# Late x groups convolved from PSUM, one diagonal for B and C, step-size groups of 2, 2, 4, 4, z gated at steps 3 to 5

## The chip, the cores and the metric

The kernel runs on all 8 cores of one Trainium2 chip: two dies, cores 0 to 3 and 4 to 7. Each core has TensorE (PE), VectorE (DVE), ScalarE (ACT), GpSimd (POOL) and SyncE (SP, which here only issues DMAs), each with its own queue of instructions that it takes in order; semaphores order the engines among each other. The metric is the device time of the slowest core in microseconds (us). The batch of 64 images is split into 8 images a core; the weights are the same for all. No core waits for another.

## What is computed

The reference passes x (64 x 2048 x 24 x 12) through four layers. The lines below are the reference's; the group normalisation ahead of each layer and the residual sum behind it are told in words, as the kernel has them.

```
tok = pooled(x) @ pe_w + pe_b                      # 9 tokens an image, 768 wide
h = layernorm(tok) * ln_g + ln_b
xs, z = split(h @ in_w)                            # 1536 each
xc = silu(conv3(xs) + conv_b)                      # along the 9 tokens, channel by channel
dbc = xc @ xproj_w                                 # 48 ranks, 16 B, 16 C
delta = softplus(d_r @ dtproj_w + dtproj_b)
dA = exp(delta[..., None] * A); dBu = delta[..., None] * Bp[:, :, None, :] * xc[..., None]
s = dA_i * s + dBu_i;  y = einsum('bdn,bn->bd', s, C_i)      # scan over the 9 tokens
y = (y + xc * D_param) * silu(z)
out = y @ out_w                                    # resized bilinearly from 3 x 3 to 24 x 12
```

## The kernel before, in words

There are three phases. `statistics` reads the 8 images of the core and takes their pooled sums and moments. `layers` runs the four layers on these small quantities (72 tokens a core: 8 images x 9). `apply` reads x again, adds the resized result and writes it out. The change touches `layers` alone, and the constants.

**Tiles.** Of the 1536 inner channels, 128 lie on the partitions: 12 tiles of 128 x 72. States are 16 to a channel, so that the recurrence of one tile is an array of 128 x 1152 (16 x 72).

**Projection and convolution.** TensorE makes the x half of the in-projection in seven groups `XG` of two tiles or one (line 92), each into one of three PSUM banks (`mm`, `bank`, `free`), in order with the other users of these banks. The products are taken from `raw_h`, tokens that are not yet normalised, with two extra columns; VectorE (`conv`, line 1077) copies these two columns for ScalarE (`sides`, from which `shifts` makes a shift), multiplies by the inverse deviation (line 1117), adds the shift (line 1122) and then convolves a tile with three instructions (lines 1093, 1098, 1103) into `us`. ScalarE makes the sigmoid of it in three functions (`conv_sig`) and VectorE multiplies (`conv_gate`, line 1135), in four groups `CONV`. GpSimd makes the normalised tokens `hid` beside it; only the gate products (z half of the in-projection) use them.

**z.** The 72 gate products go to the accumulator banks `acc[0..2]` and are spread over six places of TensorE's queue (`FILL`), to fill its gaps. ScalarE makes their sigmoid (`z_sig`) after the factors of steps `Z_STEP`, VectorE multiplies (`z_gate`) at steps `Z_TAKEN`. The output products use the same banks, so TensorE waits at line 770 for all three z groups before the first of them.

**B, C and step sizes.** The x-projection gives `dbc` (ranks, B, C by 72 tokens), copied by ScalarE at line 896. To spread B and C over all 128 partitions, VectorE makes a diagonal form of each (`diagonal`, line 1205; B in two halves, C in one piece) and TensorE multiplies with ones (`spread_b` into `mm`, `spread_c` into the two side banks, from which ScalarE copies to `c_wide` in `c_states`). The step sizes go by three groups of four tiles (`DTG`): TensorE's products into a side bank, `step_bias` on VectorE, three functions on ScalarE (`step_sizes`, lines 859 to 861), `step_size` on VectorE (line 1154).

**Recurrence.** For each of the 12 tiles (steps m): ScalarE makes the factors dA, in 16 instructions (line 886), or, for tiles 0 to 2 (`BULK`), in one (line 881) behind a VectorE multiply (`exponents`, line 1165); VectorE weighs the step (line 1168), makes the inputs (line 1178), scans (line 1202); GpSimd multiplies the states by C (line 945); VectorE sums over the states one step later (line 1182), adds the skip (line 1188) and gates (line 1193). The scan overwrites the states, so it waits for GpSimd. TensorE multiplies each gated tile with the output weights (line 681), 4 products a tile.

**Order.** All queues are written out by hand. On ScalarE, a step is: factors of tile m, then (m = 0) the C copies, then `step_sizes` of a group where its step has come, then `z_sig`. On VectorE: scan m, inputs m+1, state sum m-1, `step_bias`, `step_size`, `z_gate`, skip m-1, weigh m+2, gate m-1. At the end of a layer ScalarE copies the sums, TensorE turns them (line 781) and VectorE adds them (line 965), after which the next layer's group normalisation starts.

**Weights** come in units of 768 KB into a ring of 15 (36 units a layer: 8 for the patch embedding, 12 in-projection, 16 output). SP issues each load when TensorE has used what stood in its place.

## Time and profile before

| | |
|---|---|
| time, median of 3 runs | 785.8 us (785.73 to 786.77) |
| profiled execution | 785.52 us, its span 783.7 us (core 7, the slowest of 778.0 to 783.7) |
| TensorE | 591.4 us busy (75%), 3176 products; weight loads 418.5 us |
| VectorE | 606.7 us busy (77%), 1155 instructions |
| ScalarE | 295.0 us busy (38%), 876 |
| GpSimd | 151.5 us busy (19%), 90 |
| DMA | 175.05 MB, mean 223 GB/s |
| output products (line 681) | 384 records, 191.3 us busy, 59.0 us idle before them |
| scan (line 1202) | 48 times 2551 ns |
| factors (line 886) | 576 times 334 ns from start to end, overlapping |

The profile is of one execution, and busy shares are means over stages that have different limits; a stage is read from its timeline. A timeline row merges neighbours of one kind: start in us from the span's start, duration in us, engine, line of the code, operation, result and operands, how many, and in brackets how long the engine was idle before it and what ended the idle time. Instructions on an engine overlap a little, so a row's end may lie behind the next row's start. The granted clock of TensorE is a share of its full 2.4 GHz; 0.50 is 1.2 GHz.

### The profile page before, as it was taken

How to read it: one execution, taken by the hardware profiler on the slowest of the kernel's cores; microseconds unless marked ns; L12 is line 12 of the kernel's file. 1: busy time of each engine (PE TensorE's matmuls, PEld its weight loads, DVE VectorE, ACT ScalarE, POOL GpSimd, SP SyncE). 2: the span in 40 equal slices, each digit the busy share in tenths (PEclk: the TensorE clock that was granted, in tenths of full speed). 3: DMA queues.
4: the chain of work that ended last, by engine and by line, in shares of the span. 5: the costliest groups of instructions: out<-in, count | busy, mean ns of one | idle time of the engine just before them, and what ended most of it. 6: DMA issues, size and time to landing. Idle time of an engine off the chain costs nothing. (4 is left out here: it accounts for less than half of the span.)

```text
span 783.7 us, 9214 instructions; the slowest of 8 cores (778.0 to 783.7 us)
## 1 busy us (share of the span) xinstructions
PE 591.4 (75%) x3176; PEld 418.5 (53%) x3176; DVE 606.7 (77%) x1155; ACT 295.0 (38%) x876; POOL 151.5 (19%) x90
## 2 busy tenths in 40 slices
PE   3999008997597899939798999797899979672330
PEld 2777008996122699833248998322799763131100
DVE  1699993689998537899964688998547799958991
ACT  2676001145862203576520145862205377510000
POOL 0000010203444002144410203444002144410000
PEclk9999557999788799968988995899799669985555
DMA  9999904775285578536775862585488334769999
GB/s 269 340 333 338 340 27 121 269 237 201 76 277 173 165 249 276 167 115 204 242 240 154 268 227 81 165 277 175 164 288 271 115 122 158 244 196 321 377 354 318
DMA packets 31646, 175.05 MB, mean 223 GB/s; under 512 B 2864, under 2 KB 2992, under 8 KB 30576
## 3 DMA queue, kind: packets, MB, share of 16 engines
q1 hardware_dynamic: 27376, 155.60, 60.9%
q10 hardware_dynamic: 4224, 18.87, 6.7%
q8 instruction: 25, 0.41, 0.2%
q14 instruction: 21, 0.17, 0.1%
HBM read 155.59 MB, written 18.87 MB: 223 GB/s over the span
## 5 line engine op out<-in xcount | busy, mean ns | idle before, releaser
L681 PE MATMUL acc<-big,ys 128*72 128x512 f32 x384 | 191.3, 658 | 59.0 <-DVE zs L1140 34.5
L945 POOL TENSOR_TENSOR weighed<-st,c_wide 128x1152 f32<-128x1152 f32 x48 | 129.7, 2702 | 246.4 <-DVE st L1202 193.2
L681 PEld LDWEIGHTS acc<-big,ys 128*72 128x72 f32 x384 | 58.4, 157 | 189.0 <-issue 112.5
L886 ACT ACTIVATE dA<-delta,neg_a 128x64 f32<-128x64 f32 x576 | 140.3, 334 | 34.2 <-DVE delta L1154 18.8
L1202 DVE TENSOR_TENSOR_SCAN st<-dA,drive 128x1152 f32<-128x1152 f32 x48 | 122.5, 2551 | 6.1 <-POOL weighed L945 5.3
L630 PE MATMUL mm<-pn,big 128*128 128x96 f32 x768 | 97.6, 296 | 10.4 <-DVE pn L1027 10.4
L630 PEld LDWEIGHTS mm<-pn,big 128*128 128x128 f32 x768 | 97.0, 212 | 11.2 <-issue 11.2
L668 PE MATMUL acc<-hid,big 128*128 128x96 f32 x576 | 86.0, 318 | 0.0
L668 PEld LDWEIGHTS acc<-hid,big 128*128 128x128 f32 x576 | 82.7, 231 | 1.7 <-issue 0.8
L328 PE MATMUL sums<-big,con 128*128 128x288 f32 x256 | 63.8, 413 | 13.1 <-DMA big<-x_dram 13.1
L652 PE MATMUL mm<-raw_h,big 128*128 128x96 f32 x576 | 65.4, 275 | 0.0
L652 PEld LDWEIGHTS mm<-raw_h,big 128*128 128x128 f32 x576 | 65.0, 192 | 0.0
L1178 DVE TENSOR_TENSOR drive<-mm,step 128x1152 f32<-128x1152 f32 x48 | 64.1, 1335 | 0.9 <-DVE step L1168 0.5
L1182 DVE TENSOR_REDUCE ys<-weighed 128x72 f32<-128x1152 f32 x48 | 64.4, 1342 | 0.0
L328 PEld LDWEIGHTS sums<-big,con 128*128 128x128 f32 x256 | 49.5, 194 | 26.9 <-issue 13.0
L1054 DVE TENSOR_TENSOR sig<-mm,con 128x72 f32<-128x72 f32 x24 | 4.5, 228 | 55.7 <-PE mm L630 55.7
L818 ACT ACTIVATE ln_var<-misc 128x72 f32<-128x72 f32 x4 | 0.9, 232 | 115.9 <-PE misc L639 115.9
L724 PE MATMUL misc<-esum_m,con 128*128 128x96 f32 x32 | 9.2, 394 | 44.2 <-DVE esum_m L1042 44.2
L1338 PE MATMUL ap_acc<-spread_b,turned 27*128 27x288 bf16 x128 | 13.5, 417 | 35.2 <-DVE big L1378 22.4
L930 POOL TENSOR_TENSOR tok<-tok,mean_t 128x216 f32<-128x216 f32 x8 | 5.1, 640 | 175.2 <-DVE mean_t L1075 175.2
L342 ACT ACTIVATE junk<-big 128x2304 bf16<-128x2304 f32 x16 | 33.9, 2121 | 11.2 <-DMA big<-x_dram 10.9
L911 ACT ACTIVATE drive<-acc 72x512 f32<-72x512 f32 x16 | 9.5, 593 | 64.9 <-PE acc L681 64.9
(166 smaller groups left out, 682.9 us busy)
## 6 DMA issues: line engine op xcount, KB each, us to landing
big<-outw_dram SPq DMA_DIRECT2D x64, 768.0 KB, 5.8
big<-inp_dram SPq DMA_DIRECT2D x48, 768.0 KB, 5.5
big<-x_dram SPq DMA_DIRECT2D x13, 2304.0 KB, 18.8
big<-pe_dram SPq DMA_DIRECT2D x32, 768.0 KB, 5.9
out_dram<-big ACTq DMA_DIRECT2D x5, 2304.0 KB, 11.2
xa_more<-x_dram SPq DMA_DIRECT2D x3, 2304.0 KB, 22.0
out_dram<-xa_more ACTq DMA_DIRECT2D x3, 2304.0 KB, 16.0
xpw<-xp_dram SPq DMA_DIRECT2D x4, 576.0 KB, 8.3
```

The costliest lines, as they stand in the source:

```text
L328: ins = pe.matmul(sums[:, i % 2, c, 0:JC * 6 * W], con[:, C_ID:C_ID + P], v[:, c, :, k, :], start=(k == 0), stop=(k == 3))
L342: act.activation(junk[:], slot(big, i % SLOTS)[:, n * half:(n + 1) * half], ACT.Square, accum_out=sumsq[:, i, n:n + 1]).then_inc(x_squared, 1)
L630: ins = pe.matmul(dst[:, i * TP:(i + 1) * TP], w, rhs(i, j), start=(j == 0), stop=(j == ksteps - 1))
L652: ins = pe.matmul(dst[:, (i - lo) * TP:(i - lo + 1) * TP], w, raw_h[:, j, :], start=(i == lo and j == 0), stop=(j == KH - 1), skip_group_c ...
L668: ins = pe.matmul(acc[:, m // ZG, at:at + TP], w, hid[:, j, :], start=(j == 0), stop=(j == KH - 1))
L681: ins = pe.matmul(acc[0:TOK, c, :], ys[:, m, :], w, start=(m == 0), stop=(m == KI - 1))
L886: ins = act.activation(dA[:, n % 2, s, :].rearrange("p (b t) -> p b t", t=T)[:, :, 1:T], d, func, bias=bias, scale=neg_a[:, l, a:a + 1])
L945: pool.tensor_tensor(weighed[:, m % 2].rearrange("p t n -> p n t"), st[:], c_wide[:], ALU.mult).then_inc(weighted, 1)
L1178: dve.tensor_tensor(drive[:, m % 2], b_wide, w, ALU.mult).then_inc(driven, 1)
L1182: dve.tensor_reduce(ys[:, m, :], weighed[:, m % 2], AX.X, ALU.add).then_inc(summed, 1)
L1202: dve.tensor_tensor_scan(st[:].rearrange("p n k -> p (n k)"), dA[:, n % 2].rearrange("p n k -> p (n k)"), drive[:, m % 2].rearrange("p n k ...
L1338: ins = pe.matmul(half[:, i, 0:PIX], turned[rows, g, j * P:(j + 1) * P], spread_b[rows, :], start=True, stop=True)
```

## The change

- `LATE = 4`: x groups 4 to 6 (tiles 8 to 11) are multiplied from `hid` in place of `raw_h`, and VectorE convolves them straight from their PSUM bank; the copy of the two columns, the multiply, the shift and the add go for them. Such a bank is released when its convolve is done (`released`). The convolve of group 3 stands directly behind its add. The conv gates move: gates 0 and 1 behind convolve 4 and 5, the last two at the end.
- One diagonal for B and C together (`C_DIAG`), in two halves, in `weighed[1]`; TensorE picks B or C by a matrix of ones over the right 16 rows (`C_PICK`). The first two spreads of C stand directly behind those of B, the third behind 4 gate products.
- Step sizes in four groups of 2, 2, 4 and 4 tiles. Groups 0 and 1 are done on TensorE, ScalarE and (their bias) VectorE ahead of the first factors. On ScalarE groups 2 and 3 stand behind the factors of tiles 1 and 5; their bias on VectorE at steps 1 and 2, their `step_size` at steps 2 and 6. The steps are weighed a group at a time.
- `BULK = 12`: only tile 0 has bulk factors, for 12 of its 16 states; the other 4 and all other tiles go one instruction a state.
- `FILL` puts 13 gate products ahead of the third C spread in place of 34 ahead of the first. z is taken at steps 3, 4, 5 in place of 1, 2, 3; the gates of tiles 0 to 2 are done together at step 3.
- ScalarE no longer waits for the cleared buffers ahead of layer 0.

```diff
-C_ID, C_BLK, C_ONE, C_ONES = 0, P, 2 * P, 3 * P
+C_ID, C_BLK, C_ONE = 0, P, 2 * P
+C_PICK = C_TURN + TOK
+C_DIAG = C_PICK + 2 * P
...
-DTG = ((0, 4), (4, 8), (8, 12))
+LATE = 4
+DTG = ((0, 2), (2, 4), (4, 8), (8, 12))
-BULK = (0, 1, 2)
-FILL = ((0, 16), (16, 19), (19, 23), (23, 34), (34, 48), (48, 72))
-Z_STEP = (0, 1, 3)
-Z_TAKEN = (1, 2, 3)
+BULK = 12
+FILL = ((0, 4), (4, 7), (7, 9), (9, 13), (13, 48), (48, 72))
+Z_STEP = (2, 3, 4)
+Z_TAKEN = (3, 4, 5)
...
-    step = sb("step", [P, 2, TOK], F32)
+    step = sig
-    diag = [st[R_BC:DBC].rearrange("p n t -> p (n t)"), weighed[R_BC:DBC, 0].rearrange("p t n -> p (t n)")]
+    diag = weighed[R_BC:DBC, 1].rearrange("p t n -> p (t n)")
-    side_order = [("dt", 0), ("c", 0), ("c", 1), ("c", 2), ("dt", 1), ("dt", 2)]
+    side_uses = ([("dt", 0), ("c", 0), ("c", 2), ("dt", 3)], [("dt", 1), ("c", 1), ("dt", 2)])
...
+    def released(l, *e):
+        if from_psum(e):
+            return x_convolved, l * KI + XG[e[1]][1]
+        k = place[e] % NB
+        counted = [n for n in range(k, len(order), NB) if not from_psum(order[n])]
+        return mm_free[k], l * len(counted) + counted.index(place[e]) + 1
...
                 lo, hi = XG[g]
+                src = hid if g >= LATE else raw_h
+                if g == LATE:
+                    for n in range(len(HG)):
+                        pe.wait_ge(h_ready[n], l + 1)
...
                 step_sizes(l, 0)
+                pe.wait_ge(mean_ready, l + 1)
+                step_sizes(l, 1)
                 for k in range(NB):
                     spread_b(l, k)
+                spread_c(l, 0)
+                spread_c(l, 1)
                 gates(l, *FILL[3])
-                pe.wait_ge(mean_ready, l + 1)
-                for q in range(NB):
-                    spread_c(l, q)
+                spread_c(l, 2)
+                step_sizes(l, 2)
                 gates(l, *FILL[4])
-                for g in range(1, groups):
-                    step_sizes(l, g)
+                step_sizes(l, 3)
                 gates(l, *FILL[5])
...
-                for s in range(STATE):
+                for s in range(BULK if m == 0 else 0, STATE):
...
+                if m == 0:
+                    act.wait_ge(arg_ready, l + 1)
+                    f = dA[:, n % 2, 0:BULK].rearrange("p n (b t) -> p (n b) t", t=T)[:, :, 1:T]
+                    ins = act.activation(f, f, func, bias=bias)
...
                 step_sizes(l, 0)
+                step_sizes(l, 1)
                 for m in range(KI):
                     factors(l, m)
                     if m == 0:
                         c_states(l)
-                    for g in range(1, groups):
-                        if m == DTG[g][0] - 2:
+                    for g in range(2, groups):
+                        if m == DTG[g][0] - 3:
                             step_sizes(l, g)
...
+                g = LATE - 1
+                convolve(g, [xn[:, g % 2, i, :] for i in range(XG[g][1] - XG[g][0])])
+                for g in range(LATE, len(XG)):
+                    dve.wait_ge(mm_done, made(l, "xs", g))
+                    convolve(g, [tiles(l, "xs", g)[:, i, :] for i in range(XG[g][1] - XG[g][0])])
+                    if g - LATE < len(CONV) - 2:
+                        conv_gate(l, g - LATE)
...
+            def weigh_steps(l, g):
+                some = slice(*DTG[g])
+                dve.tensor_tensor(step[:, some, :], delta[:, some, :], us[:, some, 0:TOK], ALU.mult).then_inc(stepped, 1)
...
+                diagonal(0, STATE // 2)
                 step_bias(l, 0)
-                diagonal(l, 1, 0, STATE, diag_c)
+                step_bias(l, 1)
+                diagonal(STATE // 2, STATE)
                 step_size(l, 0)
-                exponents(l, 0)
+                exponents(l)
+                weigh_steps(l, 0)
                 dve.wait_ge(b_done, NB * (l + 1))
                 inputs(l, 0)
                 for m in range(KI):
                     scan(l, m)
-                    if m == 0 and 1 in BULK:
-                        exponents(l, 1)
                     if m < KI - 1:
                         inputs(l, m + 1)
+                    if m == 0:
+                        step_size(l, 1)
+                        weigh_steps(l, 1)
                     if m:
                         state_sum(l, m - 1)
-                    if m == 1:
-                        for g in range(1, groups):
+                    for g in range(2, groups):
+                        if m == g - 1:
                             step_bias(l, g)
-                    for g in range(1, groups):
                         if m == DTG[g][0] - 2:
                             step_size(l, g)
+                            weigh_steps(l, g)
...
+                    if m >= Z_TAKEN[0]:
+                        for k in range(0 if m == Z_TAKEN[0] else m - 1, m):
+                            gate(l, k, skipped)
```

## Rows read from the trace of the kernel before

**Rows 1.** Timeline of VectorE, layer 1: start us, us, engine, line, operation, count
```profile
307.32 0.30 DVE L1122 TENSOR_TENSOR xn<-xn,shift 128x144 f32<-128x144 f32 x1
...
308.83 0.53 DVE L1093 TENSOR_SCALAR us<-xn,vec 128x72 f32<-128x72 f32 x2
...
310.06 0.30 DVE L1122 TENSOR_TENSOR xn<-xn,shift 128x144 f32<-128x144 f32 x1
...
316.24 0.23 DVE L1135 TENSOR_TENSOR us<-us,sig 128x72 f32<-128x72 f32 x1 [0.63 <-ACT sig L846]
317.62 1.42 DVE L1208 TENSOR_TENSOR st<-dbc,con 32x576 f32<-32x576 f32 x2 [1.15 <-ACT dbc L896]
...
321.24 0.46 DVE L1154 SCALAR_TENSOR_TENSOR delta<-delta,sig 128x288 f32<-128x288 f32 x1
...
324.64 2.55 DVE L1202 TENSOR_TENSOR_SCAN st<-dA,drive 128x1152 f32<-128x1152 f32 x1
...
331.96 2.55 DVE L1202 TENSOR_TENSOR_SCAN st<-dA,drive 128x1152 f32<-128x1152 f32 x1
...
336.93 0.45 DVE L1148 TENSOR_TENSOR delta<-acc,vec 128x288 f32<-128x288 f32 x1
```

**Rows 2.** Timeline of TensorE, same stretch (each product counts twice)
```profile
297.06 13.98 PE L652 MATMUL mm<-raw_h,big 128*128 128x96 f32 x124
310.88 3.74 PE L668 MATMUL acc<-hid,big 128*128 128x96 f32 x32
314.45 2.03 PE L753 MATMUL mm<-us,xpw 128*96 128x96 f32 x22
...
317.00 0.33 PE L753 MATMUL mm<-us,xpw 128*96 128x96 f32 x2
```

**Rows 3.** Timeline of VectorE, two scans of the steady part, layer 1
```profile
374.40 2.55 DVE L1202 TENSOR_TENSOR_SCAN st<-dA,drive 128x1152 f32<-128x1152 f32 x1
...
380.04 2.55 DVE L1202 TENSOR_TENSOR_SCAN st<-dA,drive 128x1152 f32<-128x1152 f32 x1
```

**Rows 4.** Timeline of TensorE, output products of layers 1 and 2
```profile
350.56 27.86 PE L681 MATMUL acc<-big,ys 128*72 128x512 f32 x56 [11.90 <-DVE zs L1140]
...
397.06 7.09 PE L681 MATMUL acc<-big,ys 128*72 128x512 f32 x16 [0.25 <-DVE ys L1193]
...
497.14 27.85 PE L681 MATMUL acc<-big,ys 128*72 128x512 f32 x56 [4.59 <-DVE zs L1140]
...
543.63 7.09 PE L681 MATMUL acc<-big,ys 128*72 128x512 f32 x16 [0.26 <-DVE ys L1193]
```

**Rows 5.** Timeline of VectorE, first two scans of layer 2
```profile
468.95 2.55 DVE L1202 TENSOR_TENSOR_SCAN st<-dA,drive 128x1152 f32<-128x1152 f32 x1
...
477.79 2.56 DVE L1202 TENSOR_TENSOR_SCAN st<-dA,drive 128x1152 f32<-128x1152 f32 x1 [2.63 <-POOL weighed L945]
```

**Rows 6.** Timeline of GpSimd, layer 1
```profile
334.58 2.65 POOL L945 TENSOR_TENSOR weighed<-st,c_wide 128x1152 f32<-128x1152 f32 x1 [3.77 <-DVE st L1202]
```

**Rows 7.** Timeline of ScalarE, layer 1
```profile
337.41 0.44 ACT L859 ACTIVATE sig<-delta 128x288 f32<-128x288 f32 x1 [3.88 <-DVE delta L1148]
...
338.71 3.92 ACT L886 ACTIVATE dA<-delta,neg_a 128x64 f32<-128x64 f32 x16
```

**Rows 8.** Waits of 258 to 400 us: waiting for, us in total, times, longest
```profile
ACT sig L859 <- DVE delta L1148: 6.1, 2, 3.9
```

**Rows 9.** Windows, cores 7 and 0: us, TensorE busy, granted clock, DMA, GB/s
```profile
350.00:352.00 2.00, 1.44 (x2) 0.50 0.00 0
354.00:356.00 2.00, 2.00 (x6) 1.00 0.00 0
366.00:368.00 2.00, 2.00 (x5) 0.81 1.15 338
476.00:478.00 2.00, 2.00 (x11) 0.50 0.88 280
...
371.00:374.00 3.00, 3.00 (x7) 0.81 0.74 246
```

More of the change, by code:

```diff
@@ L74 @@
 NV = V_A + KI * STATE
-C_ID, C_BLK, C_ONE, C_ONES = 0, P, 2 * P, 3 * P
-C_RS, C_PS, C_LE, C_EN, C_EV, C_IE = (4 * P + T * n for n in range(6))
-C_TURN = 4 * P + 6 * T
-NC = C_TURN + TOK
+C_ID, C_BLK, C_ONE = 0, P, 2 * P
+C_RS, C_PS, C_LE, C_EN, C_EV, C_IE = (3 * P + T * n for n in range(6))
+C_TURN = 3 * P + 6 * T
+C_PICK = C_TURN + TOK
+C_DIAG = C_PICK + 2 * P
+NC = C_DIAG + STATE
 R_BC = 64
@@ L143, in constants @@
     con[0:TOK, C_TURN:C_TURN + TOK] = np.kron(np.eye(B), np.kron(u, u)).T
+    for k in range(2):
+        mine = slice(R_BC + k * STATE, R_BC + (k + 1) * STATE)
+        con[mine, C_PICK + k * P:C_PICK + (k + 1) * P] = 1.0
+        con[mine, C_DIAG:C_DIAG + STATE] = np.eye(STATE)
     spread = np.zeros((P, PIX), np.float32)
@@ L533, in bank, with from_psum @@
     def bank(l, *e):
-        n = l * len(order) + place[e]
-        return n % NB, n // NB
+        return place[e] % NB
+    def from_psum(e):
+        return e[0] == "xs" and e[1] >= LATE
+    def released(l, *e):
[4 more added lines that the diff above has]
+        return mm_free[k], l * len(counted) + counted.index(place[e]) + 1
     def freed(eng, l, *e):
-        k, use = bank(l, *e)
-        eng.wait_ge(mm_free[k], use + 1)
+        eng.wait_ge(*released(l, *e))
     pe_ends = {hi * CJ // WT - 1: g for g, (_, hi) in enumerate(PEG) if hi * CJ % WT == 0}
@@ L564, in tiles @@
     def tiles(l, *e):
[L566 removed]
+        return mm[:, bank(l, *e), :][:, 0:512 // TP * TP].rearrange("p (n t) -> p n t", t=TP)[:, :, 0:TOK]
     def gates_of(g):
@@ L601, in _ @@
             blk, one = con[:, C_BLK:C_BLK + P], con[:, C_ONE:C_ONE + P]
-            ones = con[R_BC:DBC, C_ONES:C_ONES + P]
+            pick = [con[R_BC:DBC, C_PICK + k * P:C_PICK + (k + 1) * P] for k in range(2)]
             pe.wait_ge(zeroed, 1)
@@ L617, in free @@
             def free(l, *e):
-                k, use = bank(l, *e)
-                if use:
-                    pe.wait_ge(mm_free[k], use)
-                return mm[:, k, :]
+                n = place[e]
+                if n >= NB:
+                    freed(pe, l, *order[n - NB])
+                elif l:
+                    pe.wait_ge(driven, l * KI)
+                return mm[:, n % NB, :]
             def products(l, e, first, n, ksteps, rhs):
@@ L660, in gates @@
                     pe.wait_ge(out_read, l)
-                if lo == 0:
-                    for g in range(len(HG)):
-                        pe.wait_ge(h_ready[g], l + 1)
                 for i in range(lo, hi):
@@ L710, in spread_c @@
                 dst, done = side_place(l, "c", q)
-                pe.wait_ge(diag_c, l + 1)
-                pe.matmul(dst[:, 0:hi - lo], ones, diag[1][:, lo:hi], start=True, stop=True).then_inc(done, 1)
+                pe.matmul(dst[:, 0:hi - lo], pick[1], diag[:, lo:hi], start=True, stop=True).then_inc(done, 1)
             for l in range(LAYERS):
@@ L831, in shifts @@
                     ins.then_inc(shift_ready, 1)
-                    for c in range(len(CONV) - 2):
-                        if g and CONV[c][1] == XG[g - 1][0]:
-                            conv_sig(l, c)
-                for c in range(len(CONV) - 2, len(CONV)):
+                    if g == LATE - 1:
+                        conv_sig(l, 0)
+                for c in range(1, len(CONV)):
                     conv_sig(l, c)
@@ L1080, in conv, with convolve @@
                 dve.tensor_tensor(mean_rstd[:], mean_t[:], rstd_t[:], ALU.mult).then_inc(mean_scaled, 1)
-                def convolve(g):
+                def convolve(g, x):
                     lo, hi = XG[g]
-                    x = [xn[:, g % 2, i - lo, :] for i in range(lo, hi)]
                     u = [us[:, i, 0:TOK] for i in range(lo, hi)]
@@ L1104, in convolve @@
                                                  ).then_inc(x_convolved, 1)
-                late = len(XG) - 2
-                for g, (lo, hi) in enumerate(XG):
-                    n, k = hi - lo, bank(l, "xs", g)[0]
+                for g, (lo, hi) in enumerate(XG[:LATE]):
+                    n, k = hi - lo, bank(l, "xs", g)
                     two = mm[:, k, 0:n * TP].rearrange("p (n t) -> p n t", t=TP)
@@ L1175, in inputs @@
                     dve.wait_ge(scanned, n - 1)
-                dve.wait_ge(stepped, n + 1)
-                w = step[:, m % 2, :].unsqueeze(1).broadcast_to([P, STATE, TOK])
+                dve.wait_ge(stepped, l * groups + [hi > m for _, hi in DTG].index(True) + 1)
+                w = step[:, m, :].unsqueeze(1).broadcast_to([P, STATE, TOK])
                 dve.tensor_tensor(drive[:, m % 2], b_wide, w, ALU.mult).then_inc(driven, 1)
@@ L1213, in recurrence @@
             def recurrence(l):
                 freed(dve, l, "xp", 0)
-                for half in range(2):
-                    diagonal(l, 0, half * STATE // 2, (half + 1) * STATE // 2, diag_b)
+                diagonal(0, STATE // 2)
                 step_bias(l, 0)
-                diagonal(l, 1, 0, STATE, diag_c)
+                step_bias(l, 1)
+                diagonal(STATE // 2, STATE)
                 step_size(l, 0)
-                exponents(l, 0)
-                weigh_step(l, 0)
+                exponents(l)
```

80 lines of the change are left out of this document (28 added, 52 removed).

## The prediction, made before the changed kernel was run

> **What bounds the kernel now.** I read the busy shares first: TensorE 75% and VectorE 77%, so neither is the bound alone. The timelines of both engines over one layer say which of them ends each stretch; all four layers have one pattern. In the convolution VectorE hardly idles; TensorE has its own queue of in-projection, gate and x-projection products, of which the last comes 0.5 us after it could have (gate multiply done at 316.47, last x-projection product at 317.00) [rows 1, 2]. From 317.62 to the first scan at 324.64 is one chain of VectorE and ScalarE, 7.02 us [rows 1]. Then come twelve steps, 5.64 us each in the steady part, bound by VectorE [rows 3]. TensorE starts on the output products only when all three z groups are gated (one wait ahead of the loop at line 770): 350.56 and 497.14 in layers 1 and 2, which is 25.92 and 28.19 us behind the first scan [rows 1, 4, 5]. It ends them at 404.15 and 550.72, 79.51 and 81.77 us behind the first scan, and the next layer waits for that end. So a layer is: up to the first scan; from it to the z groups (mean 27.1); from there to the end of the products (mean 53.6).
>
> In that last part TensorE has slack now: 7 of the 12 tiles go in 27.86 us without a gap, and the last two start with VectorE's tenth gate and take 7.09 us [rows 4]. VectorE, not TensorE, paces it.
>
> **Part 1, the late x groups: −2.6 us a layer.** Groups 4 to 6 (tiles 8 to 11) come from the normalised `hid` and lose copy, multiply, shift and add. A two-tile convolve is 1.23 us from 308.83 to the add at 310.06 [rows 1]; a one-tile one I take as 0.9. The add of group 3 starts at 307.32 and lasts 0.30, so: convolve(3) 307.65 to 308.9, convolve(4) to 310.1, gate 0 (0.37) to 310.5, convolve(5) to 311.4, gate 1 to 311.8, convolve(6) to 312.7, then gates 2 and 3, each behind three ScalarE functions, ready at about 313.2 and 314.0. Before, the last one was done at 316.47: −2.5 us. TensorE, which ended this stretch, must follow: its 72 in-projection products end at about 311.0 (16 gate products start at 310.88 and take until 314.45, 0.22 each); with 4 instead of 16 the x-projection starts 2.7 earlier, and its last tile at 314.43 instead of 317.00 [rows 2]. That is −2.57, and VectorE's gate 3 at 314.0 is just ahead of it. The new wait for `hid` (GpSimd has it 5 us behind the LayerNorm) is met before TensorE is through the 48 products ahead of group 4; a bank is now held until its convolve is done, but the x-projection needs it at 311.8 and has it at 310.1. Both cost nothing; without this cover each would cost at most the 2.6 won.
>
> VectorE: DVE Perf Modes, Why PSUM operands drop a tier, in the Trainium skill, says that an operand in PSUM takes the fp32 tensor_scalar out of its double-rate mode. By it the four multiplies from PSUM would cost some 0.04 us each more, 0.15 us a layer; no row shows this form.
>
> **Part 2, from dbc to the first scan: −1.9 us a layer.** Before: 7.02. After, from the start of the first diagonal (D): half diagonal 0.68; bias of 2 tiles 0.7 to 1.0, of the next 2 from 1.2 to 1.4; second half to 2.1; ScalarE's three functions on 144 columns, 0.36 each, from 1.06 to 2.15; step size to 2.5; exponents on 12 of 16 states 0.9; the weighing of two tiles 0.35; inputs from 3.75 to 5.1 (1.3); scan. ScalarE: the second group's three functions to 3.2, four factors 1.0, bulk exp 0.85, to 5.05: a tie. First scan at D+5.12, so −1.90. What goes is the 1.35 us diagonal of C, a second weighing and half of the step size. Bounds: −1.2 (all of ScalarE's instructions at their old widths) to −2.3.
>
> **Part 3, the steps up to the z groups: +14 us, of which 5 are a new stall.** Counted from the first scan. The first step gets shorter: two bulk exponents go, but scan 1 may not overwrite the states before GpSimd has read them (2.65 us from 2.6 [rows 6]), and the second group's step size (VectorE, held back by it) comes behind: scan 1 at 5.9 where it was at 7.32.
> Then ScalarE. Its queue at m=1 is: 16 factors of tile 1, **step_sizes of group 2**, 16 factors of tile 2. The step sizes wait for `step_bias(2)`, which VectorE issues in step 1 behind scan, inputs and state sum, 4.97 us behind the scan (336.93 against 331.96 in rows 1): at 5.9+4.97 = 10.9. From that bias to the end of 16 factors the trace shows 336.93 to 342.63: 5.70 [rows 1, 7]. So tile 2's factors are ready at 16.6, where VectorE is free for scan 2 at 11.6: it stands still for 5.0 us. The same wait exists in the kernel before (ScalarE waits there 6.1 us in two places [rows 8]), but one step later and ahead of tile 3, where tile 2's factors were one bulk instruction and there was room; the bulk instructions were the cover.
> From scan 2 at 16.65: step 2 is 5.64 plus the bias of group 3, a step size and a weighing of 288 columns, 6.65; step 3 has a z gate and three gates, 6.2; step 4 has a z gate, 5.9; scan 5 at 35.4, and the last z gate 4.98+0.45 behind: z is ready at 40.9. ScalarE holds that pace (it is at tile 5's factors by 32.4). In layers 0 and 1 it was 25.9, in 2 and 3 about 28 because scan 1 waited 2.63 us for GpSimd [rows 5], for TensorE's half clock (0.50) made the C spreads late [rows 9]. The spreads of C now stand ahead of most gate products, which takes that wait away; where the clock falls within the spreads, up to 2.5 us of it stay, because ScalarE's copies stand ahead of tile 1's factors. I take 1.0, bounds 0 and 2.5: z ready at 41.9.
>
> **Part 4, from z to the end of the products.** TensorE now has all 12 tiles before it, and VectorE (scan 11 at 70.5, tenth gate at 76.2) would allow an end at 76.2+7.1 = 83.3. TensorE from 41.9: 7 tiles 27.86, as before without a gap, which contains a start at half clock (1.2 GHz; 0.50 at 350) and a stretch at a granted 0.81 (366); then 5 more tiles at 7.09/2 = 3.55: 17.7. Together 45.6 with one such stretch. On core 7 it ended after some 10 us, on core 0 it still held at 371 to 374 [rows 9]; with 18 us more of dense products I add 0.9, half of a second one. 46.5, so the end is at 88.4. Bounds: 44 (12 tiles at 3.55 and 1.7 for the start at half clock, none at 0.81) and 52 (8 us for the first 1.9 tiles, the other 10.1 at 3.55/0.81 = 4.4). The weights keep up: a tile takes 1.33 units of 768 KB, one in 2.7 us or 295 GB/s, and the queue moved 338 GB/s in such a stretch [rows 9]; 15 of the 16 units are in the ring before the first product, as the last gate products free them at about 15 us (half clock: 30) behind the first scan. SP's next loads then follow the products, and TensorE needs them only in the next layer.
>
> The Trainium skill (TensorE: Matmul & The Clock Gate, The HAM clock gate) says that a current limiter holds a die at 13/16 of its clock while dense products load it on three cores or more. The 0.81 of the trace is that level, but on core 7 it was given back under load; the rule held to its word is rival 1.
>
> **The sum**, a layer: first scan −2.57−1.90 = −4.5; end of the products against first scan 88.4−80.6 = +7.8; together +3.3. The next layer's head and the last stage are unchanged and follow the end. Four layers: +13.2 on the profiled execution's 785.5 (span 783.7), the same on the median of 785.8: **799 us**. Moved z gates, gates batched at step 3, the larger constants (one load beside x) and the wait for `cleared` taken from ScalarE cost nothing: VectorE's count stays, ScalarE's first square waits for VectorE at the same time.
>
> **Rivals.**
> 1. The clock stays at 0.81 until the last product: 52 instead of 46.5, +5.5 a layer more, +35 in all: 821. For it: core 0; against: core 7 in the same layer. 0.1.
> 2. On the other side: ScalarE's stall doesn't arise, that is, tile 2's factors are not late behind group 2's step sizes. z would be ready at 36.9, the end at 83.4: +2.8−4.5 = −1.7 a layer, 779; at full clock throughout even 769. It decides from where factors of tile 2 are ready by 11.6. Against it stands the order of ScalarE's queue, which the code fixes. Some of the same effect comes if TensorE's products run faster than counted. 0.15 in all for faster.
> 3. The stall is there, but TensorE keeps full clock, with no loss in the spreads: 40.9+44 = 84.9, +4.3−4.5: no change, 785. The 0.81 of rows 9 speaks against it. 0.07.
> 4. My case, with its own range of 788 to 812: 0.68.
>
> Range: 784 to 812; above it rival 1, below it most of rival 2. A measurement of this kernel tells 0.2% (1.6 us) from no change. Faster 0.15, same 0.07, slower 0.78.
>
> **What would show it.** Right: x-projection's last product 2.5 us earlier against the LayerNorm; dbc to first scan 5.1; VectorE idle about 5 us ahead of scan 2 in each layer, ended by ScalarE's factors (line of `factors`), and ScalarE waiting for delta ahead of it; products starting 40 to 42 us behind the first scan with hardly a gap between tiles until the end. Wrong: no idle ahead of scan 2, or products that again wait for VectorE's gates in the last tiles, or 12 tiles in under 44 us.

## The result, and the profile after

The changed kernel takes 817.0 us (median of four executions: 816.2, 816.6, 817.5 and 849.8) against 785.9 us (785.7 to 786.8) of the kernel before on the same chip: 1.039 times as long, with a 95% interval of 1.038 to 1.041. The forecast was 799 us, with a range of 784 to 812. In some executions one die takes over 1% longer than the other at a lower clock; the ratios here rest on the others, and since e10 and e12 below had only one such undisturbed execution each and e14 none, their medians stand alone and carry no verdict.

The page of after, from its head, its groups and its table of cores (the third line is the granted clock in 40 slices):

```profile
span 815.7 us, 9235 instructions; the slowest of 8 cores (807.0 to 815.7 us)
PE 598.9 (73%) x3176; PEld 419.5 (51%) x3176; DVE 586.2 (72%) x1083; ACT 315.4 (39%) x1008; POOL 149.3 (18%) x90
PEclk9999557979588699777888979588799677885555
L700 PE MATMUL acc<-big,ys 128*72 128x512 f32 x384 | 196.4, 682 | 82.6 <-DVE zs L1156 82.6
die 0 (median of its cores): 815.4 us, clock 0.791
die 1 (median of its cores): 807.5 us, clock 0.796
```

VectorE lost 20 us of work (606.7 before), and TensorE stands idle for 82.6 us ahead of output products, all of it for the z groups, in place of 59.0 us, of which 34.5 were for z and the rest mostly lay between tiles. The slowest core used to be core 7 (783.7 us; core 3 had 778.0). Now it is core 3, and the dies differ by 8 us.

Timeline of VectorE, core 3, layer 1 [answers to rows 1, 5]:

```profile
324.00 0.75 DVE L1224 TENSOR_TENSOR weighed<-dbc,con 32x576 f32<-32x576 f32 x1 [1.18 <-ACT dbc L911]
...
329.41 2.56 DVE L1219 TENSOR_TENSOR_SCAN st<-dA,drive 128x1152 f32<-128x1152 f32 x1
...
337.14 2.56 DVE L1219 TENSOR_TENSOR_SCAN st<-dA,drive 128x1152 f32<-128x1152 f32 x1 [0.87 <-ACT dA L898]
...
342.12 0.45 DVE L1164 TENSOR_TENSOR delta<-misc,vec 128x288 f32<-128x288 f32 x1
347.91 2.56 DVE L1219 TENSOR_TENSOR_SCAN st<-dA,drive 128x1152 f32<-128x1152 f32 x1 [5.14 <-issue]
...
371.52 0.45 DVE L1156 TENSOR_TENSOR zs<-zs,acc 128x288 f32<-128x288 f32 x1
```

The scans stand at 329.41, 337.14 and 347.91. Ahead of the third VectorE does nothing for 5.14 us. The row puts that down to "issue", to no semaphore; what ends then is on ScalarE (same core and stretch) [answers to rows 7, 8]:

```profile
306.12 0.23 ACT L837 ACTIVATE ln_var<-misc 128x72 f32<-128x72 f32 x1 [30.10 <-PE misc L657]
...
330.29 0.60 ACT L884 ACTIVATE c_wide<-misc 128x512 f32<-128x512 f32 x1 [1.00 <-PE misc L730]
332.96 0.28 ACT L884 ACTIVATE c_wide<-acc 128x128 f32<-128x128 f32 x1 [2.08 <-PE acc L730]
333.14 3.92 ACT L898 ACTIVATE dA<-delta,neg_a 128x64 f32<-128x64 f32 x16
342.61 0.44 ACT L876 ACTIVATE sig<-delta 128x288 f32<-128x288 f32 x1 [5.55 <-DVE delta L1164]
...
343.91 3.92 ACT L898 ACTIVATE dA<-delta,neg_a 128x64 f32<-128x64 f32 x16
```

ScalarE stands 5.55 us for VectorE's bias (342.12), makes group 2's step sizes, and tile 2's factors end at 343.91 + 3.92 = 347.83, just ahead of the scan. The row of 332.96 shows another wait: 2.08 us for the last spread of C, with tile 1's factors queued behind it.

Timeline of TensorE [rows 2, 4], then its granted clock in windows of that core [rows 9; us, busy, clock, DMA share, GB/s]:

```profile
323.37 0.33 PE L770 MATMUL mm<-us,xpw 128*96 128x96 f32 x2
...
330.18 2.02 PE L687 MATMUL acc<-hid,big 128*128 128x96 f32 x8
332.14 0.79 PE L730 MATMUL acc<-weighed,con 32*128 32x128 f32 x2
...
372.02 49.13 PE L700 MATMUL acc<-big,ys 128*72 128x512 f32 x96 [20.64 <-DVE zs L1156]
```

```profile
373.00:376.00 3.00, 3.00 (x5) 0.50 0.00 0
379.00:382.00 3.00, 3.00 (x9) 1.00 0.66 248
388.00:391.00 3.00, 3.00 (x7) 0.81 1.00 283
400.00:403.00 3.00, 3.00 (x8) 1.00 0.78 248
409.00:412.00 3.00, 3.00 (x7) 0.81 0.84 260
```

All 12 tiles are one row of 49.13 us without a gap: TensorE is now the bound from 372.02 on. It begins at half clock, gets full clock, falls to 0.81 (from about 383 to 398), has full clock again for about 5 us and is at 0.81 once more until about 418: 30 us of 0.81 in 49.

### The profile page after: what moved, and what is told of

It reads as the page before. It is cut to its first block and busy times, and to the rows that moved or that the text cites. A ratio compares the mean times of both kernels' runs of the same rounds, so it can differ in the third digit from the quotient of the medians.

```text
span 815.7 us, 9235 instructions; the slowest of 8 cores (807.0 to 815.7 us)
## 1 busy us (share of the span) xinstructions
PE 598.9 (73%) x3176; PEld 419.5 (51%) x3176; DVE 586.2 (72%) x1083; ACT 315.4 (39%) x1008; POOL 149.3 (18%) x90
## 5 line engine op out<-in xcount | busy, mean ns | idle before, releaser
L700 PE MATMUL acc<-big,ys 128*72 128x512 f32 x384 | 196.4, 682 | 82.6 <-DVE zs L1156 82.6
L898 ACT ACTIVATE dA<-delta,neg_a 128x64 f32<-128x64 f32 x720 | 176.3, 333 | 36.7 <-DVE delta L1170 19.7
L961 POOL TENSOR_TENSOR weighed<-st,c_wide 128x1152 f32<-128x1152 f32 x48 | 127.6, 2658 | 254.2 <-DVE st L1219 166.6
L700 PEld LDWEIGHTS acc<-big,ys 128*72 128x72 f32 x384 | 62.2, 163 | 213.8 <-issue 130.2
L1219 DVE TENSOR_TENSOR_SCAN st<-dA,drive 128x1152 f32<-128x1152 f32 x48 | 122.6, 2553 | 34.4 <-issue 20.8
L687 PEld LDWEIGHTS acc<-hid,big 128*128 128x128 f32 x576 | 77.1, 218 | 7.1 <-issue 6.7
L687 PE MATMUL acc<-hid,big 128*128 128x96 f32 x576 | 80.4, 304 | 0.0
L1195 DVE TENSOR_TENSOR drive<-mm,sig 128x1152 f32<-128x1152 f32 x48 | 64.1, 1335 | 1.5 <-PE mm L725 1.2
L674 PE MATMUL mm<-raw_h,big 128*128 128x96 f32 x384 | 44.0, 275 | 0.0
L674 PEld LDWEIGHTS mm<-raw_h,big 128*128 128x128 f32 x384 | 43.6, 192 | 0.0
## 6 DMA issues: line engine op xcount, KB each, us to landing
xa_more<-x_dram SPq DMA_DIRECT2D x3, 2304.0 KB, 19.7
out_dram<-xa_more ACTq DMA_DIRECT2D x3, 2304.0 KB, 16.7
```

The costliest lines, as they stand in the source:

```text
L674: ins = pe.matmul(dst[:, (i - lo) * TP:(i - lo + 1) * TP], w, src[:, j, :], start=(i == lo and j == 0), stop=(j == KH - 1), skip_group_che ...
L687: ins = pe.matmul(acc[:, m // ZG, at:at + TP], w, hid[:, j, :], start=(j == 0), stop=(j == KH - 1))
L700: ins = pe.matmul(acc[0:TOK, c, :], ys[:, m, :], w, start=(m == 0), stop=(m == KI - 1))
L898: ins = act.activation(dA[:, n % 2, s, :].rearrange("p (b t) -> p b t", t=T)[:, :, 1:T], d, func, bias=bias, scale=neg_a[:, l, a:a + 1])
L961: pool.tensor_tensor(weighed[:, m % 2].rearrange("p t n -> p n t"), st[:], c_wide[:], ALU.mult).then_inc(weighted, 1)
L1195: dve.tensor_tensor(drive[:, m % 2], b_wide, w, ALU.mult).then_inc(driven, 1)
```

## The experiments

The experiments ran in four groups, each on a chip of its own. The kernel before was timed beside each: 787.0 us on the first chip, 813.7, 813.4 and 813.8 on the others. Which chip the prediction and the result were measured on is not on record; it is called the prediction's chip. Each chip was used once, so what differs between two of them may also be the hour. For that reason ratios (this kernel to the kernel before, with a 95% interval in brackets) are compared within one chip. Times counted from a layer's first scan are written with a plus: +37.7 is 37.7 us behind it.

### First chip: the stall, the place of z, the data (before: 787.0 us)

**e1: group 2's and 3's step sizes one step later on ScalarE.**

```diff
-                        if m == DTG[g][0] - 3:
+                        if m == DTG[g][0] - 2:
                             step_sizes(l, g)
```

> The changed kernel, with step sizes of groups 2 and 3 one step later on ScalarE (behind the factors of tiles 2 and 6), so that they no longer stand ahead of tile 2's factors. Theory (ScalarE's stall delays z, and the end of the output products is the start at z plus a fixed 48 us): scan 2 comes 5.6 us behind scan 1 in place of 10.8, z is ready at 38 in place of 43 us behind the first scan, products still take 47 to 49 us; -5 us a layer, 797 us. Rival (the products are bound by something else than their start, such as their weights or a clock that falls lower the earlier they start): the idle time ahead of scan 2 goes, but the products end where they did, 815 to 818 us.

Measured: 774.1 us, 0.984 [0.982, 0.985]. Timeline of VectorE, the second and third scan of layer 1:

```profile
325.90 2.56 DVE L1219 TENSOR_TENSOR_SCAN st<-dA,drive 128x1152 f32<-128x1152 f32 x1 [3.38 <-ACT dA L898]
...
331.45 2.55 DVE L1219 TENSOR_TENSOR_SCAN st<-dA,drive 128x1152 f32<-128x1152 f32 x1
```

The idle time ahead of scan 2 is gone (5.55 us behind scan 1 in place of 10.8). z is ready at +37.2 to +38.4, and the products start with it. The changed order of ScalarE is the cause of the stall. The kernel came out 23 us faster than expected. Nearly all of that is the clock on this chip: no core showed 0.81 in the output products, which take 42.8 to 44.5 us here and not 47 to 49, and e4 below shows the changed kernel itself at 794.9 us in place of 817.

**e2: e1 and z one step earlier.**

```diff
-Z_STEP = (2, 3, 4)
-Z_TAKEN = (3, 4, 5)
+Z_STEP = (1, 2, 3)
+Z_TAKEN = (2, 3, 4)
```

> As e1, and z one step earlier (sigmoids behind the factors of tiles 1, 2, 3, gating at steps 2, 3, 4). Theory: z ready at 33 us behind the first scan (ScalarE may wait 1 to 2 us for gate products), products end at about 82; -10 us a layer against the changed kernel, 777 to 780 us, under the kernel before. Rival (ScalarE now waits for TensorE's gate products ahead of tile 2's factors and gives the gain back): 790 to 797 us.

Measured: 782.3 us, 0.994 [0.992, 0.996], 8 us slower than e1. Its ScalarE, then its TensorE, in layer 1:

```profile
330.20 0.41 ACT L868 ACTIVATE zs<-acc 128x288 f32<-128x288 f32 x1 [2.79 <-PE acc L687]
...
331.47 3.92 ACT L898 ACTIVATE dA<-delta,neg_a 128x64 f32<-128x64 f32 x16
```

```profile
354.27 33.32 PE L700 MATMUL acc<-big,ys 128*72 128x512 f32 x72 [11.53 <-DVE zs L1156]
389.58 3.65 PE L700 MATMUL acc<-big,ys 128*72 128x512 f32 x8 [1.99 <-DVE ys L1210]
395.56 8.78 PE L700 MATMUL acc<-big,ys 128*72 128x512 f32 x16 [2.32 <-DVE ys L1210]
```

The rival's mechanism is what happened, though 782.3 us lies above the range of the theory (777 to 780) and below the rival's (790 to 797), both of which were written without this chip's full clock. The sigmoid of z now waits 2.79 us for the gate products, and tile 2's factors stand behind it, so that scan 2 comes at +15.3 to +16.7. The products start earlier (+35), but VectorE's gates pace them again, and between the tiles TensorE idles.

**e3: the kernel before with z late alone**, and the gates of tiles 0 to 2 together at step 3.

```diff
-Z_STEP = (0, 1, 3)
-Z_TAKEN = (1, 2, 3)
+Z_STEP = (2, 3, 4)
+Z_TAKEN = (3, 4, 5)
...
-                    if m:
-                        gate(l, m - 1, skipped)
+                    if m >= Z_TAKEN[0]:
+                        for k in range(0 if m == Z_TAKEN[0] else m - 1, m):
+                            gate(l, k, skipped)
```

> The kernel before with one part of the change alone: z sigmoids and gating at steps 2, 3, 4 and 3, 4, 5, the gates of tiles 0 to 2 done together at step 3. Theory: z is ready at 37.5 in place of 26 to 28 us behind the first scan, the twelve tiles then go without a gap in 47 to 49 us and end at 86 in place of 80; +6 us a layer, 810 us. Rival (the slack of 2 us a tile in TensorE's last tiles covers the later start): 786 to 789 us.

Measured: 788.4 us, 1.002 [1.001, 1.003], as the rival said. On the slowest core the products start at +37.3 to +39.0 in place of about +27, take 42.9 to 43.4 us in one piece and end at +80.7 to +82.0, where they always ended. On a core with full clock z may come 10 us later for almost nothing: this is the slack of rows 4.

**e4: the changed kernel with all output weights zero.** TensorE multiplies by zeros, and the layers add nothing; instructions and transfers are the same.

```diff
+    shared["outw"] = np.zeros_like(shared["outw"])
```

> The changed kernel with all output weights zero, so that the layers add nothing to x; all instructions and loads are the same. It asks whether the granted clock of 0.81 in the output products hangs on their data, and what it costs. Theory: the clock stays at full after its start at half, the twelve tiles take 43 us in place of 47 to 49, -4 to -6 us a layer, 793 to 800 us. Rival (the lower clock comes with the instructions whatever the data): 815 to 818 us.

Measured: 794.9 us, 1.010 [1.008, 1.012], products 42.8 to 44.4 us. That tells nothing of the data yet, as nothing had 0.81 on this chip. But with e1 it gives the price of the stall with no clock in it: 794.9 - 774.1 = 20.8 us, 5.2 a layer.

### Second chip: the parts, where 0.81 shows (before: 813.7 us)

**e5: the changed kernel again. e6: the kernel before again.**

> The changed kernel once more, unaltered, beside e6 to e8 on one chip. In its first profile TensorE's granted clock was 0.81 in two stretches of each layer's output products, 49 us for twelve tiles; in e1 to e4 no core showed 0.81 and twelve tiles took 43. Theory A (0.81 belongs to the chip or its load and not to the order of the kernel): if before (e6) shows no 0.81 here, this kernel shows none either, its products take 43 us, and it runs in 794 to 797 us. Theory B (0.81 comes from this kernel's order, its stall included): 815 to 818 us, with 0.81 as in the first profile, whatever e6 shows.

> The kernel before, unaltered, profiled on the same chip as e5. Theory A: it has the 0.81 stretch in its products where e5 has it, and none where e5 has none; its time hardly differs, 785 to 788 us, because its last tiles have 2 us of slack each. Theory B: its 0.81 stretch of 8 to 14 us is there as in its first profile although e1 to e4 had none.

Measured: e5 829.4 us, 1.019 [1.017, 1.021]; e6 811.9 us (one run). The chip is slower with both, and neither expectation held. In every second layer 0.81 shows in the in-projection of the kernel before too (windows of e6, core 0, layer 1):

```profile
300.00:303.00 3.00, 3.00 (x25) 0.81 0.92 246
304.00:307.00 3.00, 3.00 (x25) 0.81 0.41 92
```

There the way from the LayerNorm to the last x-projection product takes 23.55 us in place of 19.7. In e5, core 0, the layers end at +93.6, +87.6, +94.9 and +88.2, with products of 50.6, 43.9, 51.1 and 44.5 us: a layer has 0.81 mainly in its head or mainly in its output products. Where it comes in the products it stays, as windows of e5, core 0, layer 0 show (products from 218.3 to 268.8, 0.81 in the last 40.7 us of them without a break):

```profile
240.00:243.00 3.00, 3.00 (x7) 0.81 0.99 255
255.00:258.00 3.00, 3.00 (x7) 0.81 0.81 255
264.00:267.00 3.00, 3.00 (x7) 0.81 0.91 272
```

The change still loses, but 16 us and not 31: here the kernel before pays for 0.81 as well.

**e7: part 1, the late x groups, alone in the kernel before**, as the change has them, with fewer gate products in the head.

```diff
+LATE = 4
-FILL = ((0, 16), (16, 19), (19, 23), (23, 34), (34, 48), (48, 72))
+FILL = ((0, 4), (4, 7), (7, 9), (9, 20), (20, 48), (48, 72))
```

> The kernel before with the late x groups alone (tiles 8 to 11 from hid, convolved from PSUM, conv gates moved, 4, 3, 2 gate products ahead of dbc in place of 16, 3, 4, and 11 and 28 in the next two places). Theory: the last x-projection product comes 2.5 us earlier behind the LayerNorm and all behind it follows, -2.5 us a layer, 776 to 778 us. Rival (the 14 gate products that move behind the C spreads hold up z, or the convolve from PSUM is slower): 781 to 787 us.

Measured: 806.7 us, 0.992 [0.990, 0.994]: 7.0 us won, 1.8 a layer. The part itself gives what it was costed at: 17.2 us from the LayerNorm to the last x-projection product in place of 19.7, and in the layers at 0.81 20.35 in place of 23.55. Some of it is lost again (VectorE, core 2, layer 1):

```profile
342.42 2.56 DVE L1213 TENSOR_TENSOR_SCAN st<-dA,drive 128x1152 f32<-128x1152 f32 x1 [4.99 <-ACT dA L892]
```

Ahead of tile 1's factors ScalarE waits here 5.24 us for the spreads of C, which stand behind gate products at half clock, and then 1.61 us for the gate products of z. The first wait is in e6 too (5.15 us on core 0, layer 1, scan 1 at +10.1); the second is new, as with fewer gate products in the head more of them stand behind, and scan 1 comes at +11.2.

**e8: e1 and the third spread of C directly behind the second.**

```diff
-FILL = ((0, 4), (4, 7), (7, 9), (9, 13), (13, 48), (48, 72))
+FILL = ((0, 4), (4, 7), (7, 9), (9, 9), (9, 48), (48, 72))
```

> e1 (step sizes one step later on ScalarE) and the third C spread directly behind the second, without the 4 gate products between. Theory (scan 1 waits for tile 1's factors, which stand behind the third C copy on ScalarE, which waits for TensorE at half clock): scan 1 comes 6 us behind the first scan in place of 7.7 to 8.7, z and the end of the products follow, -1.5 to -2.5 us a layer against e1's 774: 765 to 768 us. Rival (the spread waits for ScalarE's first copy anyway): 772 to 775 us.

Measured: 803.7 us, 0.988 [0.985, 0.990]. ScalarE, core 0, layer 1:

```profile
334.81 0.60 ACT L884 ACTIVATE c_wide<-misc 128x512 f32<-128x512 f32 x1 [1.11 <-PE misc L730]
335.30 0.27 ACT L884 ACTIVATE c_wide<-acc 128x128 f32<-128x128 f32 x1
```

The wait of 2.08 us ahead of the last copy is gone. On this core scan 1 comes at +6.7 and z at +36.3 to +37.0. The four gate products ahead of the third spread held up tile 1's factors.

### Third chip: the same again, and the data once more (before: 813.4 us)

**e9: the changed kernel. e10: e1. e11: the changed kernel with zero output weights. e12: e8.**

> The changed kernel unaltered, beside e10 to e12 on one chip, so that they compare. Theory: 10 to 13 us a layer more from first scan to the end of the products than before, less 4 us a layer ahead of the first scan; between 8 and 31 us slower than before, more where the clock of this chip shows 0.81 in the products.

> e1 once more, on one chip with e9. Theory (the stall costs what it moves z by, 5.1 us a layer): 20 us under e9. If the products become shorter too, as they are then bound by VectorE's gates and no longer by TensorE, the difference stays 20 us or under. Rival (e1's 774 came from its chip, not from the stall): within 5 us of e9.

> e4 once more (the changed kernel, all output weights zero), beside the same kernel with its weights (e9). Theory (0.81 needs data that toggle): if e9 shows 0.81 in the products, this one shows full clock there and its twelve tiles take 43 us, up to 6 us a layer less. Rival (data do not matter): both show the same clock and differ by less than 2 us. If e9 shows no 0.81 either, nothing is told apart.

> e8 once more, beside e10: the third C spread without the 4 gate products ahead. Theory: scan 1 is 1 to 2 us earlier, and so are z and VectorE's last gate: 4 to 8 us under e10. Rival: TensorE's products, where 0.81 holds them, take the gain back: within 2 us of e10.

Measured: e9 829.1 us, 1.019 [1.017, 1.021]; e10 809.6; e11 794.6, 0.977 [0.975, 0.979]; e12 803.3. The stall is worth 829.1 - 809.6 = 19.5 us here, the gate products ahead of the third spread 809.6 - 803.3 = 6.3 (each of e10 and e12 by its median alone). And e11 settles the data: the same instructions with zero weights take 34.5 us less than e9, on every core without 0.81 in the products, and the same time as on the first chip (794.6 and 794.9). One row each of e11 (core 5) and of e12 on two cores of one run, 3 and 4:

```profile
366.61 43.25 PE L700 MATMUL acc<-big,ys 128*72 128x512 f32 x96 [19.34 <-DVE zs L1156]
```

```profile
350.90 43.28 PE L700 MATMUL acc<-big,ys 128*72 128x512 f32 x96 [13.93 <-DVE zs L1156]
...
369.07 45.43 PE L700 MATMUL acc<-big,ys 128*72 128x512 f32 x96 [11.54 <-DVE zs L1156]
```

Core 3 of e12 had no 0.81 in its products: every layer ends at +79.1, and its span is 760.4 us. Core 4, with it in head or products of each layer, has 800.9 us. Same kernel, same run.

### Fourth chip: what the kernel before hides (before: 813.8 us)

**e13: the kernel before with zero output weights. e14: e3 again. e15: e8 with the last z group one step earlier.**

```diff
-Z_STEP = (2, 3, 4)
-Z_TAKEN = (3, 4, 5)
+Z_STEP = (2, 3, 3)
+Z_TAKEN = (3, 4, 4)
```

> The kernel before with all output weights zero, all else the same: its counterpart of e4 and e11. Theory (zero data keep the clock out of 0.81; at full clock the change costs only what its later end of the products costs, about 2 us a layer): 784 to 787 us, so that the changed kernel with zero weights (794.6 to 794.9) is 8 to 10 us slower than it, and the other 22 of the 31 us on the first chip are 0.81 in products that had slack before and have none after. Rival (zero weights make both kernels faster by the same amount, the clock is no part of the difference): about 765 us, 30 under the changed kernel's.

> e3 once more (the kernel before, z at steps 3 to 5 alone). On the chip of e3, without 0.81, it cost 0.2%. Theory (the later z takes the slack out of the products, and 0.81 then lengthens the layer): where before shows 0.81 in its products, this one is 3 to 6 us a layer slower, 12 to 24 us in all; without 0.81 again within 0.3%. Rival (late z by itself is free on any chip): within 0.3%.

> e8 with the last z group one step earlier (two sigmoids behind the factors of tile 3, the last z gate at step 4). Theory: z ready at 33 in place of 36.5 us behind the first scan, so that products held by 0.81 end up to 3 us earlier a layer; at full clock they are bound by VectorE's gates and it gains nothing. Against before: 0.975 to 0.985. Rival (ScalarE's two sigmoids hold up tile 4's factors and VectorE's steps by 2.4 us a layer): 0.985 to 0.995.

Measured: e13 786.5 us, 0.966 [0.960, 0.972]. Against e11 (794.6) that is the change at full clock: +8.1 us, 1.0%. The first chip alone gives the same: 794.9 (e4) less 787.0 is 7.9 us. The kernel before takes 786.5 us without 0.81 anywhere and 785.9 us on the prediction's chip, where its own products fell to 0.81 [rows 9]: there 0.81 cost it nothing that can be measured. Layer 0 on core 2 of both shows how. First the kernel before on the prediction's chip, its first seven tiles, its last two, and two windows (0.81 from 215 to 230 and from 234 to 249):

```profile
205.38 28.58 PE L681 MATMUL acc<-big,ys 128*72 128x512 f32 x56 [11.87 <-DVE zs L1140]
...
251.53 7.09 PE L681 MATMUL acc<-big,ys 128*72 128x512 f32 x16 [1.31 <-DVE ys L1193]
```

```profile
226.00:229.00 3.00, 3.00 (x7) 0.81 0.91 250
235.00:238.00 3.00, 3.00 (x7) 0.81 0.88 301
```

then e13, without 0.81:

```profile
251.85 7.09 PE L681 MATMUL acc<-big,ys 128*72 128x512 f32 x16 [0.25 <-DVE ys L1193]
```

With first scans at 179.47 and 179.75 both end at +79.2. So 30 us of 0.81 vanish between VectorE's gates, where the same 30 us lengthen core 3 of the changed kernel by 5.7. In e6, core 0, layer 0 has 44.6 us of it and ends at +80.7, 1.5 us later. The heads are another matter: on chips where 0.81 reaches them the kernel before loses time too, 813.8 against 786.5 us on this one.

e14: 826.2 us (813.4 to 834.2), beside 813.8 of its kernel before; the spread is wide, and the time alone decides nothing. Its output products in the profiled run (813.4 us), layer 1, on core 0 and on core 7:

```profile
361.82 51.53 PE L681 MATMUL acc<-big,ys 128*72 128x512 f32 x96 [22.84 <-DVE zs L1140]
...
362.66 44.43 PE L681 MATMUL acc<-big,ys 128*72 128x512 f32 x96 [22.84 <-DVE zs L1140]
```

Both start 36.85 us behind the first scan and stay at half clock for 6 us. Core 0 then has 39.1 us of 0.81 and ends at +88.4; core 7 has none and ends at +81.3. With late z, 0.81 costs 7.1 us in this layer, where the kernel before lost 1.5 to 44.6 us of it. That is the step that decided the case, seen without the rest of the change, in one run and layer by layer; how much it adds to the time of the whole kernel e14 does not show.

e15: 805.1 us, 0.990 [0.981, 0.998]. The rival was right here too: the last sigmoid of z waits for gate products (2.83 us and more), tile 4's factors stand behind it, and scan 4 comes 9.0 to 11.3 us behind scan 3 in place of 6.2. z is earlier by up to 3 us, but the kernel is not faster by it (e8 0.988).

No version runs faster than e1 and e8, which beat both kernels: the kernel before by 1.6% (e1, on the first chip) and by 1.2% (e8, where 0.81 is frequent).

## Why the prediction was wrong

Per layer, counted from the first scan where nothing else is said; core 7, on which the sum was built, and core 3, which became the slowest:

| step | forecast | core 7 | core 3 |
|---|---|---|---|
| LayerNorm to last x-projection | -2.57 | -2.45 | -2.45 |
| from there to the first scan | -1.90 | -1.69 | -1.46 |
| idle ahead of scan 2 | 5.0 | 5.1 | 5.1 |
| products start | 41.9 | 43.2 | 43.2 |
| products take | 46.5 | 47.8 | 49.1 |
| end, against before's end | +7.8 | +10.0 | +12.3 |
| a layer in all | +3.3 | +5.9 | +8.4 |

**Right: part 1.** From the row of ln_var on ScalarE to the last x-projection product it is 323.37 - 306.12 = 17.25 us in the changed kernel. Before, it was 317.00 [rows 2] less the start of this row of core 7:

```profile
297.26 0.23 ACT L818 ACTIVATE ln_var<-misc 128x72 f32<-128x72 f32 x1 [30.12 <-PE misc L639]
```

which is 19.74. VectorE's multiplies in the convolution, a pair from SBUF and a pair from PSUM (core 3 of after):

```profile
316.51 0.55 DVE L1108 TENSOR_SCALAR us<-xn,vec 128x72 f32<-128x72 f32 x2
...
317.75 0.61 DVE L1108 TENSOR_SCALAR us<-mm,vec 128x72 f32<-128x72 f32 x2
```

From PSUM a pair takes 0.06 us more, 0.03 us an instruction. The Trainium skill (VectorE: DVE Perf Modes, Why PSUM operands drop a tier) says that such an operand costs the faster mode; the trace agrees, with these 0.03 us where the prediction's estimate by that rule was 0.04.

**Right: the stall**, by its own arithmetic: from the bias to tile 2's factors 342.12 to 347.83, 5.71 us (forecast 5.70), and idle time of 5.14 us (5.0), 5.1 in every layer. e1 takes it away and with it 5.2 us a layer, the same order undone; the rival that it would not arise falls. Right too: the products start only with z, run without a gap, and TensorE replaces VectorE as the bound.

**Mis-sized: from dbc to the first scan.** It took 5.41 us in layer 1 (324.00 to 329.41) against 5.12; the gain came out 0.2 to 0.4 us a layer smaller than forecast.

**Mis-sized: the spreads of C in part 3.** Scan 1 came at +7.6 to +8.9 and not at +6.9, so z came 1.3 us later. The prediction knew that ScalarE's copies stand ahead of tile 1's factors, but gave it 1.0 us as a matter of clock alone. It did not count the four gate products ahead of the third spread (330.18 to 332.20 in the rows above, at half clock). The kernel before made tile 1's factors in one bulk instruction and had room there; with 16 instructions the wait of 2.08 us counts in full. e8 takes these products away: scan 1 comes at +6.7 at the latest, and the kernel is 6.3 us faster (e12 against e10).

**Failed: the length of the products.** The forecast was 45.6 with one stretch at 0.81 and "half of a second one". The base was right: 12 tiles without 0.81 take 42.8 to 44.5 us, the start at half clock included (e1, e4, e11; forecast 44). Of 0.81 core 7 had two stretches of 18 to 24 us together in each layer, core 3 two of 15 us: 30 x 0.19 = 5.7 us on top, as its 49.1 us show. The bounds of 44 and 52 held the value; the choice in them did not. Rival 1, 0.81 until the last product, was not what happened on this chip: core 3 has full clock again for about 5 us. But it was the nearest in time (821), and on the second and third chip it is what happened: e5, core 0, layer 0 stays at 0.81 to the end and takes 50.6 us (rival 1: 52). Rival 3, full clock without any loss, is the case of e4: 794.9 us and not 785, since the terms of the start and of the head were too small there as well.

**Failed: the core on which the sum stands.** The prediction took the slowest core of before, 7, though rows 9 showed that core 0 held 0.81 longer. In the kernel before that made no difference, since VectorE paced the products; in the changed kernel it decides which core is last. On core 7 alone the kernel would have come out at 807.8 + 1.8 us, inside the range. The sum from 799 to 817: on core 3 a layer is 8.4 and not 3.3, of which 1.3 start, 2.6 length, 0.6 the head, 0.6 a base of 80.0 in place of 80.6: 5.1, four times 20.4. Core 3's layer 0 also starts 1.8 us later, 2.3 us come between the layers and behind the last, and core 3 had 5.7 us less than core 7 to begin with: 18.8 us, the distance from the forecast span of 796.9 to 815.7.

**What the 31 us are.** At full clock everywhere the change costs 8 us: the stall of 20 is set against some 12 that the rest brings (e1 is 12.9 under before on the first chip). The other 23 us are 0.81 in products that have no slack left. Before, VectorE paced TensorE (last tiles 5.6 us apart, 3.6 us busy), and a slower clock went into the gaps. The rows of core 2 shown with e13 say so for the kernel before, e14 shows it with z alone, e11 and e13 with the data alone. The two terms come from several chips; that the changed kernel with zero weights takes the same time on two of them, and that the first chip alone gives the same 8 us, is what makes the split worth stating. Why 0.81 differs from chip to chip, die to die and layer to layer, and why it is given back in the products on the prediction's chip and not on the second to fourth, stays open: no experiment here moved it but the data.

## What to carry to other kernels

- When a bulk instruction is split, or work is put ahead of a step in an in-order queue, look for what the shorter instruction used to cover: here both waits (group 2's step sizes, the last spread) had stood in the kernel before, harmless. Putting the step sizes one step later and the gate products behind the spreads turns a loss of 1.9% into a gain of 1.2% (e5, e8).
- Slack of TensorE behind a slower engine is not waste if its clock can fall: 30 us of 0.81 cost a layer nothing with the slack and 5.7 us without it. Before a change makes TensorE the bound, look at the granted clock of every core, not of the slowest, and cost the products at the lowest clock that any shows.
- If two kernels are compared by what the clock does, run both on the same chip: here the same pair differed by 1.9% on the second and third chip and by 3.9% on the prediction's.

## What the runs showed of the hardware

- The granted 0.81 hangs on the data: e9 and e11 have the same instructions and differ in the values of the output weights alone (and so in the tokens that later layers see), 829.1 and 794.6 us; e11 shows no 0.81 on any core in heads or products. By the Trainium skill (TensorE: Matmul & The Clock Gate, The HAM clock gate) a peak-current limiter takes a die to 13/16 and all-zero operands don't trip it; the traces agree on the level and on the zeros, but in e12 (next point) it did not take a whole die. The Trainium skill also says there that the limiter holds while the load lasts. The rows of e5 agree with that, 0.81 for 40.7 us until the last product; the rows of core 3 of the changed kernel, at full clock from 400 to 403 in the midst of gapless products, show it given back under load in another run, and the measurement decides.
- Chips (or hours) differ: with random data and all 8 cores busy, the first chip showed no 0.81 in the output products of any profiled kernel (e1 to e3); the three others and the prediction's did. On two cores of a die it can be absent while another pair has it (e12: cores 2 and 3, without it in all four layers, at 762.6 and 760.4 us; cores 0 and 1, with some 40 us of it in layer 2's products, at 782.0).
- Where 0.81 had come in a layer's head, that layer's products mostly had little of it (1 to 6 us in e5); without it in the head they had about 40 us of it or none. It is no rule: in e7, core 0, layer 1 has 23.4 us of it in the head and 52.2 in the products.
